# The division of the attention context by the softmax sums moved to ScalarE in the first eight items

### Which function is being tuned?

```python
h = jnp.maximum(_layernorm(x, axis=-1), 0.0)
q, k, v = (_heads(h @ W + b) for W, b in ((Wq, bq), (Wk, bk), (Wv, bv)))
scores = jnp.einsum('bhqd,bhkd->bhqk', q, k) / np.sqrt(HEAD_SIZE)
bias = jnp.where(adj, 0.0, NEG)[:, None]
probs = jax.nn.softmax(scores + bias, axis=-1)
ctx = jnp.einsum('bhqk,bhkd->bhqd', probs, v)
ctx = ctx.transpose(0, 2, 1, 3).reshape(B, S, H)
return x + (ctx @ Wf + bf)
```

### Which lines change?

For the contexts of items 0 to 7 VectorE takes only the reciprocal, in slots 2 to 9 as before. ScalarE multiplies each of the six heads (128 partitions x 64) by its inverse sum in an activation of its own, in slots 3 to 10, between the first query/key chunk and the normalised rows of x. A new semaphore tells GpSimd, TensorE and VectorE that this is done. The rest of the items is as before.

```diff
@@ -35,6 +35,7 @@
 MIX_BEHIND = 2
 TURN_BEHIND = 3
 OUT_BEHIND = 8
+ACT_MIXES = 8
 STORE_BEHIND = 10
 C_RING = 6
 Y_RING = 4
@@ -169,6 +170,7 @@
         s_p_turned = [sem(f"s_p_turned{i}") for i in range(2)]
         s_pv = sem("s_pv")
         s_inv = sem("s_inv")
+        s_act_context = sem("s_act_context")
         s_context = sem("s_context")
         s_c_hi = sem("s_c_hi")
         s_c_lo = sem("s_c_lo")
@@ -191,6 +193,12 @@
                 eng.wait_ge(s_first_resid, m + 1)
             else:
                 eng.wait_ge(s_resid, m - EARLY + 1)
+
+        def context_ready(eng, t):
+            if t < ACT_MIXES:
+                done(eng, s_act_context, t)
+            else:
+                done(eng, s_context, t - ACT_MIXES)
 
         def has(g):
             return 0 <= g < B
@@ -334,7 +342,7 @@
             nc.gpsimd.memset(v_hi[:, :, :, D:V1], 1.0).then_inc(s_ones, 1)
 
             def split_context(t):
-                done(pool, s_context, t)
+                context_ready(pool, t)
                 landed(pool, s_c_turned[(t - 2) % C_RING], (t - 2) // C_RING)
                 nc.gpsimd.tensor_copy(c_half[:, t % 2, 0, :], context[:, t % 2, :]).then_inc(s_c_hi, 1)
                 done(pool, s_c_hi, t)
@@ -469,6 +477,14 @@
                 nc.scalar.activation(p_half[:, p % 2, 0, :].rearrange("p (r n) -> p r n", r=2), scores[p % 2],
                                      ACT.Copy).then_inc(s_p_hi, 1)
 
+            def normalise(mix):
+                done(act, s_inv, mix)
+                done(act, s_c_lo, mix - 2)
+                for h in range(HEADS):
+                    last = nc.scalar.activation(context[:, mix % 2, h * D:(h + 1) * D], ctx_sum[:, h, 0:D], ACT.Copy,
+                                                scale=inv_sum[:, h:h + 1])
+                last.then_inc(s_act_context, 1)
+
             def first_high(j):
                 done(act, s_h, j)
                 nc.scalar.activation(h_half[:, j, 0, :], h_rows[:, j, :], ACT.Copy).then_inc(s_h_hi, 1)
@@ -478,6 +494,8 @@
                 if g % 2 == 0 and has(g - SPLIT_BEHIND):
                     high_half(g - SPLIT_BEHIND)
                 chunk(k, 0)
+                if 0 <= g - MIX_BEHIND - 1 < ACT_MIXES:
+                    normalise(g - MIX_BEHIND - 1)
                 if has(g + NORM_AHEAD):
                     normalise_x(g + NORM_AHEAD)
                 chunk(k, 1)
@@ -516,7 +534,7 @@
             for g in range(B - 2, B):
                 exponentials(g)
                 high_half(g)
-            done(act, s_context, B - 1)
+            context_ready(act, B - 1)
             landed(act, s_c_turned[(B - 3) % C_RING], (B - 3) // C_RING)
             nc.scalar.activation(c_half[:, (B - 1) % 2, 0, :], context[:, (B - 1) % 2, :],
                                  ACT.Copy).then_inc(s_last_c_hi, 1)
@@ -611,7 +629,11 @@
 
             def normalise(mix):
                 done(dve, s_pv, mix)
+                if mix <= ACT_MIXES:
+                    done(dve, s_act_context, mix - 1)
                 nc.vector.reciprocal(inv_sum[:, :], ctx_sum[:, :, D]).then_inc(s_inv, 1)
+                if mix < ACT_MIXES:
+                    return
                 done(dve, s_inv, mix)
                 done(dve, s_c_lo, mix - 2)
                 nc.vector.tensor_tensor(context[:, mix % 2, :].rearrange("p (h d) -> p h d", h=HEADS),
@@ -792,7 +814,7 @@
                 ring = mix % 2
                 landed(pe, s_p_turned[ring], mix // 2)
                 done(pe, s_v_lo, mix)
-                done(pe, s_context, mix - 1)
+                context_ready(pe, mix - 1)
                 vi = mix % V_RING
                 for h in range(HEADS):
                     turned = (h % 2) * C + h // 2
```

### What did one profiled run look like?

How to read it: one execution, slowest core, us unless ns; L and a number is a source line. 1 busy time by engine, 2 the same in 40 slices (tenths; PEclk the granted TensorE clock), 3 DMA queues, 4 the chain that set the end, 5 groups by cost and what they waited for, 6 DMA issues and landing times.

```text
span 939.1 us, 27955 instructions
## 1 busy us (share of the span) xinstructions
PE 916.1 (98%) x10430; PEld 702.0 (75%) x10430; DVE 844.4 (90%) x1819; ACT 632.8 (67%) x1549; POOL 641.5 (68%) x1030
## 2 busy tenths in 40 slices
PE   6889999999999999999999999999999999999997
PEld 5667777777777777777777777777777777777774
DVE  5899999999999999999999999999999999999885
ACT  4577676676676676676676676676676676676662
POOL 3787767767767767767767767777777777777631
PEclk8999999999999999999999999999999999999999
DMA  6389999799789999899889889989799989799777
GB/s 187 70 147 169 166 161 189 158 171 190 164 164 186 163 169 186 164 167 185 161 163 194 163 170 185 164 162 192 158 175 184 165 167 182 158 177 182 152 123 177
DMA packets 460375, 157.50 MB, mean 168 GB/s; under 512 B 425888, under 2 KB 460192, under 8 KB 460240
## 3 DMA queue, kind: packets, MB, share of 16 engines
q1 hardware_dynamic: 457872, 153.35, 87.1%
q10 hardware_dynamic: 2272, 2.17, 0.7%
q0 software_dynamic: 96, 0.20, 0.1%
HBM read 29.82 MB, written 25.17 MB: 59 GB/s over the span
## 4 chain that ended last, share of the span: by engine, by line
PE 90%; DVE 3%; DMA 2%; ACT 2%; SPq 1%; issue 1%; POOL 1%; ACTq 0%; DVEq 0%; POOLq 0%
PE ps_proj L221 76%; PE ps_scores L775 7%; PE ps_ctx L799 2%; PE ps_ctx L801 2%; PE ps_ctx L803 2%; DMA h_turned<-h_half 1%; DVE masked L587 1%; ACT ps_scores L462 1%; DVE p_half L599 1%; DMA p_turned<-p_half 1%; DVE neg_max L593 0%; DMA x_in<-in_x_dram 0%; DMA c_turned<-c_half 0%; SPq L251 0%; DVE qk_lo L573 0%
## 5 line engine op out<-in xcount | busy, mean ns | idle before, releaser
L221 PE MATMUL ps_proj<-h_turned,w_hi 128*128 128x256 f16 x2304 | 386.3, 273 | 7.7 <-DMA h_turned<-h_half 4.4
L221 PE MATMUL ps_proj<-h_turned,w_lo 128*128 128x256 f16 x1152 | 314.9, 273 | 0.0
L447 ACT ACTIVATE qk_hi<-ps_proj,b_up 128x256 f16<-128x256 f32 x384 | 181.8, 475 | 111.9 <-PE ps_proj L221 111.7
L221 PEld LDWEIGHTS ps_proj<-h_turned,w_hi 128*128 128x128 f16 x2304 | 217.0, 98 | 34.2 <-issue 6.0
L462 ACT ACTIVATE ps_scores<-masked,neg_max 128x128 f32<-128x128 f32 x768 | 233.6, 360 | 2.9 <-DVE neg_max L593 2.6
L339 POOL CAST c_half<-context 128x384 f16<-128x384 f32 x127 | 64.9, 511 | 216.1 <-DVE context L617 213.6
L573 DVE SCALAR_TENSOR_TENSOR qk_lo<-ps_proj,b_up,qk_hi 128x256 f16<-128x256 f32 x384 | 183.4, 479 | 19.4 <-ACT qk_hi L447 17.9
L221 PE MATMUL ps_proj<-w_hi,c_turned 128*128 128x384 f16 x768 | 187.3, 326 | 2.7 <-DMA c_turned<-c_half 2.7
L221 PE MATMUL ps_proj<-w_hi,h_turned 128*128 128x384 f16 x768 | 188.0, 327 | 0.9 <-DVE qk_lo L573 0.9
L454 ACT ACTIVATE v_hi<-ps_proj 128x384 f16<-128x384 f32 x128 | 63.3, 495 | 158.8 <-PE ps_proj L221 158.8
L376 POOL TENSOR_TENSOR resid<-x_in,out_bias 128x384 f32<-128x384 f32 x124 | 123.9, 1000 | 9.9
(11 more groups left out here) (66 smaller groups left out, 1589.9 us busy)
## 6 DMA issues: line engine op xcount, KB each, us to landing
x_in<-in_x_dram SPq DMA_DIRECT2D x63, 384.0 KB, 3.9
out_dram<-y_out SPq DMA_DIRECT2D x63, 384.0 KB, 3.1
adj_in<-in_adj_dram SPq DMA_DIRECT2D x64, 32.0 KB, 3.2
h_turned<-h_half SPq DMA_TRANSPOSE x128, 3.4
p_turned<-p_half SPq DMA_TRANSPOSE x128, 4.6
c_turned<-c_half SPq DMA_TRANSPOSE x128, 3.0
w_raw<-in_L_gnn_Wq_dram SPq DMA_DIRECT2D x1, 576.0 KB, 5.5
w_raw<-in_L_gnn_Wv_dram ACTq DMA_DIRECT2D x1, 576.0 KB, 5.8
```

The source lines that it names most:

```text
L221: last = nc.tensor.matmul(o, w, m, start=start and i == 0, stop=stop and i == len(pairs) - 1)
L447: nc.scalar.activation(qk_hi[:, (k // 2) % 2, a, c, :], chunk_bank(k, c)[:, 0:PAIR], ACT.Identity, bias=b_up[:, a, c:c + 1]).then_inc(s_ch ...
```

### How fast was the old version?

| what | value |
|---|---|
| time, median of 3 | 942.67 us (941.59 to 942.78) |
| the profiled execution's own time, its span | 940.88 us, 939.1 us |
| busy over the span: PE, VectorE, ScalarE, GpSimd | 98%, 90%, 67%, 68% |
| busy from 60 to 70 us: PE, VectorE, ScalarE, GpSimd | 9.41, 9.43, 7.27, 8.86 us |
| busy from 400 to 500 us: PE, VectorE, ScalarE, GpSimd | 100.00, 92.35, 69.06, 70.34 us |
| granted TensorE clock, mean | 0.996 |
| the division on VectorE (L617) | 128 times, 557 to 560 ns |
| ScalarE high half of the values (L454), start and the idle time before it, in an even slot | 76.96 us, 2.21 us |

### What was expected?

VectorE was taken to bind without the output product, TensorE from slot 8. Per slot 1.5 - 0.32 - 0.56 = 0.6 us lost, over five slots 3.1 us: 942.7 + 3.1 = 945.8 us, range 942.2 to 948.6 us.

### Did it help?

About level: a run takes 0.35% more time than it did.

The changed kernel takes 945.11 us (median of 10 runs, 943.95 to 948.4), the kernel before 941.69 us (median of 10 runs, 941.04 to 944.52). The ratio is 1.0035 with a 95% interval of 1.0024 to 1.0046: 3.4 us slower. The profiled execution after took 945.04 us, with a span of 943.2 us; its granted clock was 0.996, as before.

The account below looks back on a forecast made before the run.

Parts of the forecast that it names:

- Without the output product VectorE binds: Before slot 8, VectorE, busy 9.43 us of 60 to 70 us, sets the pace with its hand-overs to and from ScalarE.
- 1.5 us per slot: Six added activations on ScalarE, ahead of the normalised rows and second chunk's high half, estimated at 0.25 us each.
- the slack of 0.32 us: Hand-over from ScalarE's second-chunk high half to VectorE's matching low half: 0.32 us of the added work is absorbed.
- VectorE's saving of 0.56 us: One multiplication per slot leaves VectorE, which comes 0.56 us earlier; subtracted from the added activation time.
- The forecast 0.6 us a slot: Loss per slot on the loop maxima, exponentials, high half, low half, scores: 1.5 - 0.32 - 0.56 = 0.6 us.
- Slots 4 to 8 pay, slots 9 and 10 are covered by TensorE: Five slots lose 0.6 us each, 3.1 us; TensorE's work covers slots 9 and 10, VectorE's weight split slot 3.
- The late contexts cost nothing: Contexts reach GpSimd and the transposing queue later, but their consumers are five slots away: no cost.
- The rival, 940.0 us: VectorE's stream absorbs ScalarE's delay; the removed 0.56 us counts in most of slots 2 to 7; over 0.2% faster, chance 0.14.

### Why was the prediction right, and which of its steps were not?

**The outcome.** Forecast were 945.8 us, 3.1 us slower; measured were 945.11 us, 3.4 us slower than 941.69 us. Direction and mechanism were right; that the size came so close is in part luck, as shown below. The main cause is the one that was named: six activations on ScalarE, put ahead of the high halves that VectorE needs for the low halves, the masked scores and the row maxima, lengthen the round of each two slots (measured between VectorE's row maxima of even slots) from 12.30 to 13.88 us. With the activations added and nothing taken from VectorE, writing a spare buffer, the rounds were again 13.88 and 13.89 us; with a single copy of 0.37 us in their place the kernel took 942.15 us against 941.6 us, no measurable difference.

**"Without the output product VectorE binds", with its hand-overs to and from ScalarE, failed as far as VectorE's own work goes.** This was read from 9.43 us of busy time in 10 us; TensorE was busy for 9.41 us of the same 10 us. With VectorE's multiplication left out and nothing added, the kernel took 941.33 us against 941.72 us, ratio 1.0001 (0.999 to 1.0011), and a round took 12.26 and 12.08 us in place of 12.30 and 12.29 us. Removing 0.48 us a slot, start to start, gave back 0.48 us in the whole stretch. The round of before runs through SyncE's queue and the transposed probabilities, through TensorE, ScalarE and VectorE in turn, and TensorE, busy for 11.52 of 12.29 us, was still busy for 11.67 of 12.08 us with VectorE relieved. An engine can be 94% busy in such a round with next to nothing to give. The Trainium skill, page Perfetto Trace Analysis, section Identifying the Most-Contended Engine, says to find the bottleneck engine by occupancy (for TensorE by other measures) and to optimise it first; for VectorE in this stretch the measurement says otherwise.

**"1.5 us per slot" for the activations was too high.** From start to start the six took 1.18 us, 0.20 us each, where 0.25 us was estimated from activations of twice the columns. The Trainium skill, page ScalarE: Activation LUTs, section Rules for kernel authors, budgets about 0.3 us an activation with a bias given per partition, and 0.83 ns an element; by it one of 64 columns comes to an estimated 0.35 us. The records of single activations here, with a scale given per partition in place of the bias, are 0.296 to 0.360 us long and agree, but six of them in a row took 1.18 us and not six times that, since the records overlap.

**Of the two credits against it, the slack of 0.32 us was nearly right and VectorE's saving of 0.56 us was not there.** What a slot lost was 0.79 us (half of 13.88 - 12.30), so 0.39 us of the 1.18 us was absorbed. None of it was VectorE's saving, which is 0.48 us from start to start: with the multiplications kept on VectorE the rounds were the same. The saving showed only behind slot 8, where keeping it away made the way to the scores of slot 12 25.61 us long in place of 25.13 us. The forecast 0.6 us a slot was 1.5 less 0.88; the measured one is 1.18 less 0.39. Two terms were too large, with opposite signs, and partly cancelled; that the sum came out better than its parts is luck.

**"Slots 4 to 8 pay, slots 9 and 10 are covered by TensorE" was nearly right.** The forecast was five slots of 0.6 us. By the row maxima the loss was 0.94 us from slot 2 to 4, 1.58 us to slot 6, 1.60 us to slot 8, 4.12 us in all. From there to the scores of slot 12 the changed kernel took 25.13 us and the kernel before 26.05 us, which gave 0.92 us back: behind slot 8 TensorE's work binds, and it bound the kernel before earlier. Left are 3.20 us.

**"The late contexts cost nothing" held for this kernel, with little room.** The forecast was that the contexts reach GpSimd and the transposing queue later, and that this is worth nothing. With the context on time and the activations kept, the rounds were the same. But with the same six activations moved behind the chunks, where the context comes later still, TensorE waited 5.3 us in 60 to 95 us for the transposed probabilities (0.2 us with the change), and the kernel took 948.9 us. The argument that the consumer is five slots away overlooks that the context's transpose stands ahead of the probabilities' in one in-order queue, whose consumer is one slot away.

**The rival, 940.0 us, fell with its premise.** It held that later idle time evens out ScalarE's delay and that the 0.56 us taken from VectorE count in most of slots 2 to 7. With VectorE relieved alone next to nothing came of them. ScalarE's idle time behind the hand-over (2.2 us before the values) didn't even things out where the change put the work, and moving the activations there didn't help either.

### What carries over to other kernels?

Before work is moved from the busiest engine, ask what it would give back: relieve it alone, and look at the spacing of one repeated instruction. Here relieving VectorE, 94% busy, gave nothing that could be measured, while 1.18 us a slot on ScalarE, 73% busy, cost 3.4 us. The receiving engine is priced by what stands behind the insertion in its order, and by what the moved result's consumer holds up behind itself in a shared queue, not by its idle share. Six activations of 64 columns (1.18 us) took three times as long as one over all 384 columns without scale (0.37 us), so count instructions, too.

### What did the runs show of the hardware that was not expected?

- Activations overlap in the records: 128x64 with a scale per partition took 0.324 us each in the records (median of 48), but followed one another at 0.20 us; one of 128x384 without scale took 0.37 us to the next start.
- TensorE's granted clock went down at the end of the profiled execution of one of these kernels and stayed up with the change: 0.80 from 935 to 938 us and 0.50, the 1.2 GHz level, from 938 to 940 us with the addition alone, against 1.00 in both stretches with the change. The rest of the span behind the scores of slot 12 was 826.2 us in place of 824.5 to 824.9 us. In the five executions with the activations behind the chunks, the time went with the mean granted clock: 945.78 us at 0.998, 946.82 at 0.996, 948.9 at 0.995, 949.53 at 0.994, 949.87 us at 0.993. On the same chip the kernel before took 940.44 us in its execution at 0.998 and 941.0 to 942.0 us in those at 0.996, so at an equal clock the two are 5.1 to 5.3 us apart, near what the stretch shows (5.37 us), and I estimate the other 1.9 us of the medians' difference as clock. Mean clocks under 0.996 came in 3 of 5 executions of this kernel, 4 of 5 with the addition alone, 6 of 12 with the single copy, 2 of 12 with the removal alone, 1 of 10 with the change, and 5 of 23 and 1 of 17 of the kernel before. What lowers it is open; the single copy has it often, though its TensorE waits no longer than before (2.9 us against 3.0 us from 50 to 119 us).
